# Side-tile copies moved within a channel group, and narrower side products, in a fused depthwise-convolution kernel

## The diff under test

ACT's four copies per block, `side_piece`, follow the first eviction of each group of four channels instead of the last. The products with `ends` take, of each group of eight weight columns, the first three and the last three instead of all eight in two halves of four: 144 columns instead of 192, read and written in runs of three elements.

```diff
-        left_right = [picked(ps[u][:, :], 0, (PERIOD, GROUPS), (VEL + 4, 2), (1, 4)) for u in range(CR)]
+        left_right = [picked(ps[u][:, :], 0, (PERIOD, GROUPS), (VEL + PERIOD - PAD, 2), (1, PAD)) for u in range(CR)]
...
                         S.copy(gst[s].rearrange("p (g e s) -> p g e s", e=2, g=GROUPS), conv_groups(ps[s][:, 0:OUT3]))\
                             .then_inc(conv_out, 1)
+                        if s == 0 and (more or i == 0):
+                            side_piece(jj * 2 + (i + 1), 1 - i, g)
                         if s == 1 and (more or i == 0 or g < 2):
                             high_taps(n, jj * 8 + (i * 4 + g + 2), g % 2)
-                    if more or i == 0:
-                        side_piece(jj * 2 + (i + 1), 1 - i, g)
...
                     mm(up_down[u], tiles(side[i][:, :]), w[:, T1:TCH].rearrange("p (u f) -> p u f", u=2))
-                    last = mm(left_right[u], tiles(ends[i][:, :]), w[:, OUT3:T1], stop=(a == 2))
+                    last = mm(left_right[u], tiles(ends[i][:, :]), picked(w, OUT3, (PERIOD, GROUPS), (PERIOD - PAD, 2), (1, PAD)), stop=(a == 2))
```

## What the kernel has to compute

```python
h = relu(einsum('bchw,oc->bohw', x, pw1_w) + pw1_b)        # phase A
# mask of the top 128 channels, and a scale and shift of the taps: phase B
sel = (h * mask)[:, :128]
for i, (ksz, base) in enumerate([(3, dw3), (5, dw5), (7, dw7)]):
    w = base[:128][None] * (1.0 + scale_i) + shift_i       # per image
    outs.append(depthwise_conv(sel, w))                    # phase C
x1 = einsum('bchw,oc->bohw', concat(outs), pw_w) + pw_b + x   # phase D
# second layer: 16 projections, 2-D DFT, gain by angle, back, mixed into x1
out = x1 + einsum('bmhw,cm->bchw', x_enh, w_out)           # mix, phase C of the next image
```

## Baseline

| | before |
|---|---|
| time, median of 3 | 4974.69 us |
| time of the profiled execution / its span | 4970.51 / 4968.7 us |
| PE, PE weight load busy | 4360.4 (88%), 3041.2 (61%) us |
| DVE, ACT, POOL busy | 2919.8 (59%), 2603.8 (52%), 1470.2 (30%) us |
| mean granted TensorE clock | 0.936 |
| DMA moved | 1209.74 MB, mean 243 GB/s |
| chain that ended last | PE 58%, DVE 13%, issue 12%, DMA 6%, ACT 4% |

### Its profile

The page is one execution under the profiler, slowest core; times in us unless marked ns, Lnnn a source line. Parts: engine busy times, 40 slices in busy tenths (PEclk is TensorE's granted clock), DMA queues, the critical chain, the costliest instruction groups (busy, mean ns, idle before and its releaser), DMA issues.

```text
span 4968.7 us, 107018 instructions
## 1 busy us (share of the span) xinstructions
PE 4360.4 (88%) x31816; PEld 3041.2 (61%) x31816; DVE 2919.8 (59%) x5667; ACT 2603.8 (52%) x4329; POOL 1470.2 (30%) x1416
## 2 busy tenths in 40 slices
PE   8789988899888998899988999889998899888963
PEld 4676557665676656766567555675566665666641
DVE  5772479524795257942679336882368724687233
ACT  5664456544565455653556445565356544565410
POOL 1435113350143402434033430325212251133500
PEclk9899999999999999999999999999998999999975
DMA  5369539994499845998469974799647996399938
GB/s 163 119 217 331 197 105 317 315 328 170 130 320 318 294 172 153 320 323 289 147 188 315 330 240 154 231 311 331 218 146 246 309 335 209 119 288 323 328 106 283
DMA packets 872687, 1209.74 MB, mean 243 GB/s; under 512 B 122734, under 2 KB 519583, under 8 KB 872384
## 3 DMA queue, kind: packets, MB, share of 16 engines
q1 hardware_dynamic: 823232, 1167.98, 70.4%
q0 software_dynamic: 49152, 37.87, 3.6%
HBM read 689.64 MB, written 478.15 MB: 235 GB/s over the span
## 4 chain that ended last, share of the span: by engine, by line
PE 58%; DVE 13%; issue 12%; DMA 6%; ACT 4%; SPq 3%; POOL 2%; DVEq 1%; ACTq 0%; POOLq 0%
PE ps L1292 19%; PE ps L1302 9%; PE ps L1239 6%; PE ps L1151 6%; DMA conv_out<-work 4%; PE ps L1135 3%; DVE work L865 3%; PE ps L1120 2%; ACT side L564 2%; PE ps L1158 2%; PE ps L1140 2%; DVE work L870 2%; DVE yst L890 2%; PE ps L1324 1%; DVE work L713 1%
## 5 line engine op out<-in xcount | busy, mean ns | idle before, releaser
L1239 PE MATMUL ps<-work,arena 128*128 128x384 f16 x3072 | 1071.7, 349 | 111.2 <-DVE work L870 72.7
L922 DVE SCALAR_TENSOR_TENSOR yst<-ps,xr 128x512 f32<-128x512 f32 x512 | 329.9, 686 | 1055.9 <-PE ps L1292 1004.9
L1239 PE MATMUL ps<-work,side 128*128 128x224 f16 x3072 | 828.7, 270 | 89.5 <-ACT side L564 89.5
L467 POOL DMA_DIRECT2D ends<-arena x384 | 209.1, 547 | 2290.1 <-DVE arena L722 1360.8
L1292 PE MATMUL ps<-work,pwh 128*128 128x512 f16 x3072 | 755.3, 383 | 68.1 <-issue 65.6
L591 ACT COPY work<-ps 128x384 f32<-128x384 f32 x1024 | 483.1, 488 | 574.8 <-PE ps L1239 371.1
L1239 PE MATMUL ps<-work,ends 128*128 128x192 f16 x3072 | 784.1, 255 | 0.0
L865 DVE TENSOR_TENSOR work<-work,k_mask 128x2304 f16<-128x2304 f16 x512 | 692.4, 1352 | 4.9 <-PE ps L1239 1.2
L1239 PEld LDWEIGHTS ps<-work,arena 128*128 (+1 forms) x3072 | 445.9, 145 | 235.8 <-issue 207.3
L502 POOL TENSOR_TENSOR work<-work 128x1536 f16<-128x1536 f32 x128 | 396.8, 3100 | 648.0 <-ACT work L616 648.0
L1292 PEld LDWEIGHTS ps<-work,pwh 128*128 128x128 f16 x3072 | 302.5, 104 | 381.9 <-issue 83.7
(11 more groups left out here) (184 smaller groups left out, 6945.9 us busy)
## 6 DMA issues: line engine op xcount, KB each, us to landing
xr<-in_x SPq DMA_DIRECT2D x512, 512.0 KB, 7.3
conv_out<-work SPq DMA_DIRECT2D x1024, 192.0 KB, 4.1
block_out<-yst SPq DMA_DIRECT2D x256, 512.0 KB, 5.8
xr<-block_out SPq DMA_DIRECT2D x256, 512.0 KB, 5.6
out<-yst SPq DMA_DIRECT2D x256, 512.0 KB, 4.2
arena<-conv_out SPq DMA_DIRECT2D x128, 768.0 KB, 8.1
work<-conv_out SPq DMA_DIRECT2D x120, 768.0 KB, 7.9
work<-in_onehot SPq DMA_DIRECT2D x64, 720.0 KB, 4.1
```

What stands on the lines that cost most here:

```text
L922: ins = V.scalar_tensor_tensor(out=yst[g][:, h, :], in0=ps[2 * g + h][:, :], scalar=1.0 / (PW1_SCALE * PW_SCALE), in1=xr[s][:, h, :], op0= ...
L1239: return T.matmul(out, lhs, rhs, start=start, stop=stop, skip_group_check=True)
```

## Timing with the edit

Slower: a run takes 1.6% more time than it did.

| | before | after |
|---|---|---|
| time, median | 4971.64 us (4 runs) | 5051.18 us (4 runs, 5042.64 to 5058.25) |
| ratio to before, 95% interval | | 1.0159 [1.0140, 1.0179] |
| profiled span | 4968.7 us | 5056.4 us |
| DVE waits for the taps' cast | 99.6 us | 201.1 us |
| ACT waits for a store before an eviction | 196.8 us | 546.0 us |

The kernel became 1.6% slower, where 4930 us had been forecast. The profiled execution of the changed kernel is the slowest of its four (5058.25 us), so the spans lie 87.7 us apart and the medians 79.5.

A forecast was written before the change was run, and what follows sets the result against it. VectorE, 92 to 94% busy in the convolution stage, was taken to set the pace. Gains of 60 and 5 us less 20 us made 45 us, giving 4930 us, with a range of 4885 to 4985 us.

The forecast's parts named there:

- VectorE sets the pace, so time can be won only where it waits: Convolution stage: VectorE, 92 to 94% busy, sets the pace; it waits 99.6 us in all for ScalarE's cast of the taps.
- The wait of PE for the last copy: Block boundaries: the last copy holds PE 1.63 us, 89.5 us over 56 boundaries; finishing it three channels earlier removes this.
- VectorE's wait falls by perhaps 60 us: Of VectorE's 99.6 us waiting for the cast, mostly put down to block boundaries, perhaps 60 us vanish.
- The narrower products with `ends`: `ends` products: 60 ns at 144 columns against 80 at 192; 3072 free at most 61 us of PE, 5 us counted.
- take back 20 us of the gain: Every group: copy ahead of second eviction and cast, 1.79 us later unless ScalarE would idle, plus store waits; 20 us lost.
- the strongest way to a slower time: Cast later than VectorE's slack in 256 groups: net loss 0.2 us each, about 50 us, 5025 us; chance of slower 0.17.

## Review

### Why the prediction was wrong

The main cause of the measured slowdown (5051.18 us against 4971.64) is the place of ScalarE's copy relative to its wait for a store, in the seven images whose convolution stage also carries the final mix of the image before; with the copies moved alone the kernel took 5043.82 us. A group of four channels has four evictions with four stores. The sync queue issues these in order, then the mix's requests, and only then the next group's first store. The mix's requests wait for VectorE's mix addition, which VectorE makes directly behind the product that needs ScalarE's cast. So there is a loop: first eviction, second eviction, cast, VectorE's product and mix addition, the mix's requests, the next group's first store, its landing, the first eviction of the group after that. In the changed kernel the queue stood waiting for the addition in 164 of 224 groups. A second way round leads through the third and fourth eviction and their stores to the same requests.

Behind the last eviction the 1.79 us copy ran beside the loop, largely in time in which ScalarE waited anyway. Behind the first eviction it is part of both ways. The first eviction to the fourth takes 3.70 us instead of 2.95, and the groups' pitch grew from 6.41 to 6.83 us. That is less than the copy, and the evictions' waits for PE fell at the same time, from 371.1 us in all to 142.0: the 196 copies in the seven stages take 351 us, the stages lost 92.2. ScalarE's waits for stores rose from 196.8 to 546.0 us, VectorE's for the cast from 99.6 to 201.1, of which 161.7 stand in every fourth group.

From kernel to kernel VectorE's wait for the cast follows the loss; ScalarE's wait for a store does not (sums of the whole execution):

| kernel | seven stages with the mix | VectorE waits for the cast | ScalarE waits for a store |
|---|---|---|---|
| before | 1405.4 us | 99.6 us | 196.8 us |
| narrower products alone | 1407.9 us | 102.1 us | 196.2 us |
| whole change, next group's first store ahead of the mix requests | 1420.1 us | 124.1 us | 213.7 us |
| whole change, copies of half the length | 1445.3 us | 143.8 us | 561.1 us |
| whole change, copy behind the cast | 1464.7 us | 157.5 us | 473.1 us |
| before, next group's first store ahead of the mix requests | 1478.5 us | 170.2 us | 262.3 us |
| copies moved alone | 1493.9 us | 199.4 us | 553.5 us |
| whole change | 1497.6 us | 201.1 us | 546.0 us |

Point by point:

- *VectorE sets the pace, so time can be won only where it waits.* Right, and for the loss too: its wait for the cast grew by 101.5 us, the span by 87.7, and in the table above the two go together from kernel to kernel.
- *The wait of PE for the last copy at the boundaries of the blocks of 16 channels, 89.5 us over 56 of them, vanishes.* Right: none is left. It was worth little in time: 3.7 us in the first image, and no gain that shows in the others.
- *VectorE's wait falls by perhaps 60 us.* Wrong. It fell only in the first image, 8.8 to 5.8 us; that stage is 3.7 us shorter. In each of the other seven it rose, 11.6 to 14.9 us before, 25.8 to 29.8 after, though the boundary wait is gone there as well. In the first image, then, a third of this wait went with the boundaries, and not the 60% assumed.
- *The narrower products with `ends`, the tiles to the left and right, free up to 61 us of PE, of which 5 us count.* Wrong in sign. With the narrower products alone three products took 361 ns instead of 341, the first image's stage 8.4 us more, the kernel 0.10% more [0.00, 0.19]. Together with the moved copies they cost the first image nothing (160.6 us against 161.0 with the copies moved alone). The time of a product was scaled with its columns, while the form of its access changed from runs of four to runs of three. The Trainium skill, "PSUM — Partial Sum Buffer", Specifications (TRN2), states that PSUM has 8-byte cachelines and that any non-contiguous access pattern slows matmuls significantly. By that rule the runs of three had to be suspect; the trace agrees for them, with 92 ns for 144 columns (0.64 ns a column), and does not for the runs of four, where 192 columns took 83 ns (0.43 ns a column), no more per column than the contiguous product with the tile itself, `arena` (163 ns for 384, 0.42).
- *The copy, now ahead of the second eviction and the cast, and the waits for stores with the DMA at its limit take back 20 us of the gain.* This is the step that failed. The direction was seen, and named as the strongest way to a slower time with 5025 us, but the size was a guess and no row was read for it: with the copies moved alone the seven stages grew by 88.5 us in all, with whatever the boundaries gave back already in it. The 5025 us came nearer than the forecast partly by luck: they were made of 0.2 us in each of 256 groups, while the groups of the first image lost nothing and those of the other seven 0.41 us each. Also, the loss did not come from DMA bandwidth. With only the order of the sync queue's requests changed, the changed kernel took 4972.52 us, with the same bytes. That a queue issues in order, and holds a ready store behind requests that are not ready, is what the rows to be read would have shown: 1.07 us from the end of a first eviction to its store's issue in images with the mix, 0.16 in the first.

What the runs tie together: with only the copies moved the kernel took 5043.82 us; with the whole change and the next group's first store issued ahead of the mix requests, 4972.52; with that order of the queue and the copies left in their old place, 5045.54; with the copy behind the cast instead of ahead of it, 5011.37; with copies of half the length 4965.52, or by estimate 4991 to 4999 without what the shorter copies save outside the loop. That the loop has exactly the members named is read from the traces, and the sums over it were not measured apart.

The Trainium skill, "DMA: Bandwidth & Descriptors", Issuing engines are not separate DMA queues, says that issuing from several engines only saves the sequencer's time, "usually small relative to the DMA itself". For a single store the trace agrees: its issue took 0.33 to 0.39 us in the group looked at, against 4.27 us from issue to landing. But a store also stands behind the other requests of its queue and what they wait for: a first store was held up by 1.92 us on average and 3.78 us in every fourth group. No run here issued the stores from another engine.

What stays open: how much of the loss each of the two ways round carries; why stores first with the late copy costs as much as 78 us, beyond where its waits stand; and whether it is the reading of the weights or the writing of PSUM in runs of three that slows the products.

### What to carry to other kernels

Before moving work on an engine off one wait, list the engine's other waits and see which of them the work fills now: here moving the copies from just ahead of ScalarE's wait for a store to just behind it, 351 us of copies in seven images, cost about 90 us, paid in 28 of an image's 32 groups to save one wait in every fourth. Ask of each wait whether the engine that sets the pace feels it: ScalarE's waits for stores could grow to 561 us or shrink to 262 without telling the loss, VectorE's wait for the cast told it each time. Where one queue carries several streams of requests, follow a ready request to its issue; a stream that waits holds up all that stand behind it, and the best place of the work and the order of the queue have to be chosen together. Fewer columns are not always a shorter product: here 144 columns in runs of three took longer than 192 in runs of four. Read the pitch of a product with the new access form before counting on it.

### What the hardware showed that was not expected

A product with `ends` of 144 columns, read and written in runs of three, took 92 ns to the next product's start, and the `arena` product behind it 173 ns; with 192 columns in runs of four it was 83 and 163 (medians of products without a wait between them). Three quarters of the columns thus took 20 ns more for a triple of products. Taken alone, this cost 8.4 us in the first image, where PE had little idle time (22.67 of 25 us busy before), and nothing that can be seen in the others; with the copies moved as well it cost the first image nothing either.
